# Cross-attention: the queries' weights split ahead, weighting between maxima, keys and values, and the first batch's latents alone at the beginning

## What was changed

In the kernel before, all eight tiles of latents are loaded, normalized, turned and kept; queries, keys and weights of a unit are split in one piece of 768 columns. The new kernel loads, normalizes and turns the two tiles of the first batch first, straight into the bank KQ; the other six are normalized by VectorE during the first unit's keys and turned, a batch at a time, at the beginning of the unit two ahead. The weights of queries and own keys (512 columns) are split on their own, two steps ahead of those of the context's keys. The queries of a unit are projected before the maxima of the unit before it are turned. The weighting of a step is divided and stands between the next keys and values, and in the last step between the scorings for the maxima. The first unit's last values stand between its last scorings. The splitting of the next batch's chunks comes four steps later.

The core of the diff:

```diff
         def chunk_due(u, d):
-            at = (u % PAIRS - 2) * STEPS + d - 3
+            at = (u % PAIRS - 2) * STEPS + d - 7
...
         def _(sp):
-            sp.dma_start(X1[:, :, :], x.rearrange("b (t p) d -> p (b t) d", p=P)).then_inc(x_loaded, 16)
-            sp.dma_start(bo_sb, bo.rearrange("(a d) -> a d", a=1).broadcast_to([P, D])).then_inc(x_loaded, 16)
-            sp.dma_start(wo_sb[:, :, :], wo.rearrange("(c p) n -> p c n", p=P)).then_inc(x_loaded, 16)
+            sp.dma_start(X1[:, 0:QT, :], x[0, :, :].rearrange("(t p) d -> p t d", p=P)).then_inc(x_loaded, 16)
...
             load_pair(0)
-            for c in range(CHUNKS):
+            load_chunk(0, 0)
+            load_values(0)
+            load_chunk(0, 1)
+            sp.dma_start(X1[:, QT:TT, :], x[1:B, :, :].rearrange("b (t p) d -> p (b t) d", p=P)).then_inc(rest_loaded, 16)
+            sp.dma_start(bo_sb, bo.rearrange("(a d) -> a d", a=1).broadcast_to([P, D])).then_inc(rest_loaded, 16)
+            for c in range(2, CHUNKS):
                 load_chunk(0, c)
-                if c == 1:
-                    load_values(0)
+            sp.dma_start(wo_sb[:, :, :], wo.rearrange("(c p) n -> p c n", p=P)).then_inc(rest_loaded, 16)
...
         def _(dve):
...
-            dve.wait_ge(x_loaded, 48)
-            norm.normalize(dve, 0, X1, xl)
...
+            dve.wait_ge(x_loaded, 16)
+            norm.normalize(dve, 0, X1[:, 0:QT, :], xl_first)
             split_own(0)
             split_q(0)
             for g in range(NG):
                 split_keys(0, g)
+                if g == 1:
+                    dve.wait_ge(rest_loaded, 48)
+                    norm_rest.prepare(dve, 0, X1[:, QT:TT, :])
                 for qt in range(QT):
                     if g >= 1:
                         reduce_max(0, g - 1, qt)
+                if 2 <= g < 5:
+                    for t in (2 * g - 4, 2 * g - 3):
+                        norm_rest.apply(dve, 0, X1[:, QT:TT, :], xl_next, t)
...
         def _(pe):
...
-            project_queries(0)
-            for g in range(NG):
+            pe.wait_ge(ident_ready, 1)
+            turn_own(0)
+            pe.wait_ge(setup, 3)
+            project_queries(0)
+            for g in range(NG - 1):
...
-            for qt in range(QT):
-                score_for_max(0, NG - 1, qt, 0)
+            project_keys(0, NG - 1, 0, 0)
+            for qt, j in enumerate(group_tiles(NG - 1)):
+                score_for_max(0, NG - 2, qt, 0)
+                project_values(0, j, 0)
+            score_for_max(0, NG - 1, 0, 0)
+            project_queries(1)
+            score_for_max(0, NG - 1, 1, 0)
             values = HG
             turn_maxima(0, values)

             for u, d in steps():
                 v = u + 1
                 following = v < U
+                weighed = step_tiles(d - 1)
                 if following and d == 0:
-                    project_queries(v)
                     project_keys(v, 0, v * NG * QT, values)
+                    if own_due(u, d) is not None:
+                        turn_own(own_due(u, d))
                 if following and d >= 1:
                     score_for_max(v, d - 1, 1, values)
                 for j in step_tiles(d):
                     score(u, j)
-                if following:
+                maxima = (v * NG + d) * QT + 1
+                if following and d < STEPS - 1:
                     score_for_max(v, d, 0, values)
...
+                    project_keys(v, d + 1, maxima, values)
+                    if d == 0 and u > 0:
+                        sum_probs(u - 1)
+                    for j in weighed[0:1]:
+                        weigh(u, j)
                     for c, j in v_due(u, d):
                         project_values(c, j, maxima)
                         values += 1
-                if d == 0 and u > 0:
-                    sum_probs(u - 1)
-                for j in step_tiles(d - 1):
-                    weigh(u, j)
...
+                    for j in weighed[1:2]:
+                        weigh(u, j)
+                elif following:
+                    weigh(u, weighed[0])
+                    score_for_max(v, d, 0, values)
+                    weigh(u, weighed[1])
+                    score_for_max(v, d, 1, values)
+                    weigh(u, HG - 1)
+                    for c, j in v_due(u, d):
+                        project_values(c, j, maxima)
+                        values += 1
+                    if u + 2 < U:
+                        project_queries(u + 2)
+                    turn_maxima(v, values)
```

More of the change, by code:

```diff
@@ L96, in __init__, with prepare @@
         self.per_call = 3 * n + self.STEPS
-    def normalize(self, dve, calls, x, out):
+    def prepare(self, dve, calls, x):
         n, done = self.n, self.done
@@ L120, in normalize, with apply, done_prepared @@
                                  ALU.mult).then_inc(done, 2)
[L121 to L124, removed]
+    def apply(self, dve, calls, x, out, t):
+        self.done_prepared(dve, calls)
+        dve.tensor_scalar(out[:, t, :], x[:, t, :], self.agg[:, t, 0:1], self.rstd[:, t:t + 1],
+                          ALU.subtract, ALU.mult).then_inc(self.done, 1)
+    def done_prepared(self, dve, calls):
+        dve.wait_ge(self.done, calls * self.per_call + 2 * self.n + self.STEPS)
+    def normalize(self, dve, calls, x, out):
+        self.prepare(dve, calls, x)
+        for t in range(self.n):
+            self.apply(dve, calls, x, out, t)
     def root(self, act, calls):
@@ L153, in cross_attention @@
         ctx_lo = sb("xa_ctx_lo", [P, DC, N2], F32R)
-        with nc.sbuf_tensor("xa_xl_T", [P, DC, B * N1], F32) as xl_T:
-            pass
-        own_lo = sb("xa_own_lo", [P, DC, B * N1], F32R)
+        xl_next = sb("xa_xl", [P, TT - QT, D])
+        own_lo = sb("xa_own_lo", [P, DC, N1], F32R)
         own_hi = sb("xa_own_hi", [P, DC, N1], F32R)
@@ L170, in cross_attention @@
         q_lo = sb("xa_q_lo", [P, 2, N1], F32R)
-        with nc.sbuf_tensor("xa_xl", [P, TT, D], F32) as xl:
-            pass
         k_hi = sb("xa_k_hi", [P, SLOTS, N1], F32R)
@@ L182, in cross_attention @@
         probs = sb("xa_probs", [P, RING, 2 * 2 * N1])
+        xl_first = probs[:, 0, 0:QT * D].rearrange("p (t d) -> p t d", t=QT)
         prob_sum = sb("xa_prob_sum", [P, 2 * 2 * N1])
@@ L189, in cross_attention @@
         x_loaded = sem("xa_x_loaded")
-        norm = Norm(sb, sem, "xa_norm", TT)
+        rest_loaded = sem("xa_rest_loaded")
+        norm = Norm(sb, sem, "xa_norm", QT)
+        norm_rest = Norm(sb, sem, "xa_norm_rest", TT - QT)
         setup = sem("xa_setup")
@@ L193, in cross_attention @@
         bias_added = sem("xa_bias_added")
[L194 to L195 removed]
+        own_turned = sem("xa_own_turned")
         own_hi_done = sem("xa_own_hi_done")
@@ L201, in cross_attention @@
         w_loaded = sem("xa_w_loaded")
+        wqk_hi_done = sem("xa_wqk_hi_done")
+        wqk_split = sem("xa_wqk_split")
         w_hi_done = sem("xa_w_hi_done")
@@ L262, in k_pieces, with own_due @@
             return [(at, 1, 0), (0, 1, 1)]
+        def own_due(u, d):
+            return u // PAIRS + 1 if d == 0 and u % PAIRS == 2 and u + 2 < U else None
         def v_due(u, d):
@@ L298, in load_values @@
             def load_values(c):
+                sp.wait_ge(wqk_split, max(1, 2 * c))
                 sp.wait_ge(w_split, max(1, 2 * c))
@@ L343, in split_chunk, with split_query_weights @@
                                    ctx_hi[:, :, at].bitcast(F32), ALU.subtract).then_inc(ctx_split, 1)
+            def split_query_weights(v):
+                pool.wait_ge(wqk_hi_done, v + 1)
+                pool.tensor_tensor(w_lo[:, 0:2, :, :].rearrange("p k c n -> p (k c n)"), w_raw[:, 0:2 * DC * P],
+                                   w_hi[:, 0:2, :, :].rearrange("p k c n -> p (k c n)").bitcast(F32),
+                                   ALU.subtract).then_inc(wqk_split, 1)
             def split_weights(v):
                 pool.wait_ge(w_hi_done, v + 1)
-                pool.tensor_tensor(w_lo[:, :, :, :].rearrange("p k c n -> p (k c n)"), w_raw,
-                                   w_hi[:, :, :, :].rearrange("p k c n -> p (k c n)").bitcast(F32),
+                pool.tensor_tensor(w_lo[:, 2, :, :].rearrange("p c n -> p (c n)"), w_raw[:, 2 * DC * P:],
+                                   w_hi[:, 2, :, :].rearrange("p c n -> p (c n)").bitcast(F32),
                                    ALU.subtract).then_inc(w_split, 1)
@@ L355, in split_values_weights @@
                                    ALU.subtract).then_inc(wv_split, 1)
+            split_query_weights(0)
             split_weights(0)
@@ L360, in _ @@
                 split_chunk(0, c)
-            pool.wait_ge(x_loaded, 48)
-            pool.wait_ge(norm.done, norm.tiles_done(0, TT))
+                if c == 5:
+                    split_query_weights(1)
+            split_weights(1)
+            pool.wait_ge(rest_loaded, 48)
```

(100 more changed lines are left out.)

14 lines of the change are left out of this document (4 added, 10 removed).

## The program it belongs to

```python
x = x + xattn(layernorm(x), ctx_1024, Wq1, Wk1, Wv1, Wk2, Wv2, Wo, bo)

def xattn(x1, x2, Wq1, Wk1, Wv1, Wk2, Wv2, Wo, bo):
    q = split_heads(x1 @ Wq1)
    k = concatenate([split_heads(x1 @ Wk1), split_heads(x2 @ Wk2)], axis=1)
    v = concatenate([split_heads(x1 @ Wv1), split_heads(x2 @ Wv2)], axis=1)
    attn = softmax(einsum('bihd,bjhd->bhij', q, k) * 64 ** -0.5)
    return einsum('bhij,bjhd->bihd', attn, v).reshape(B, 256, 512) @ Wo + bo
```

## Where the time went without the edit

| | before |
|---|---|
| median of 3 runs | 1687.1 us (1685.04 to 1692.69) |
| profiled execution: time / span | 1682.53 us / 1680.8 us |
| TensorE busy | 1475.6 us, 88% |
| VectorE busy | 1128.8 us, 67% |
| ScalarE busy | 711.3 us, 42% |
| GpSimd busy | 448.6 us, 27% |
| TensorE busy in 0 to 40 us | 19.29 us |
| TensorE busy in 200 to 1200 us | 933.35 us |
| TensorE busy in 1142 to 1190 us (last unit) | 39.49 us |

### One profiled run, no edit

The page is one execution under the profiler, slowest core; times in us unless marked ns, Lnnn a source line. Parts: engine busy times, 40 slices in busy tenths (PEclk is TensorE's granted clock), DMA queues, the critical chain, the costliest instruction groups (busy, mean ns, idle before and its releaser), DMA issues. The chain is left out here.

```text
span 1680.8 us, 29549 instructions
## 1 busy us (share of the span) xinstructions
PE 1475.6 (88%) x11988; PEld 1130.3 (67%) x11988; DVE 1128.8 (67%) x1287; ACT 711.3 (42%) x954; POOL 448.6 (27%) x270
## 2 busy tenths in 40 slices
PE   5999999999999999999999999999497787826996
PEld 4777776776776677677667777777264444526996
DVE  4587578557657855865876586486586899654663
ACT  3444344434434433343444344344336333223773
POOL 4300024000002400000230010000122999533885
PEclk9999999999999999999999999999799999967998
DMA  5000021000002100000210000000203900092333
GB/s 172 13 11 11 1 86 48 1 14 11 11 14 73 48 1 14 13 9 14 86 35 1 14 20 1 2 1 2 83 1 137 276 1 0 1 324 93 58 63 59
DMA packets 62371, 76.50 MB, mean 46 GB/s; under 512 B 6368, under 2 KB 47968, under 8 KB 61840
## 3 DMA queue, kind: packets, MB, share of 16 engines
q1 hardware_dynamic: 57152, 68.51, 13.3%
q0 software_dynamic: 5088, 6.11, 2.5%
HBM read 58.39 MB, written 17.25 MB: 45 GB/s over the span
## 5 line engine op out<-in xcount | busy, mean ns | idle before, releaser
L496 DVE TENSOR_REDUCE xa_maxes<-psum 128x2 f32<-128x1024 f32 (+1 forms) x288 | 332.5, 1161 | 268.9 <-PE psum L677 268.9
L422 ACT ACTIVATE xa_probs<-psum 128x1024 f32<-128x1024 f32 x272 | 269.1, 1026 | 325.4 <-PE psum L710 312.5
L517 DVE TENSOR_TENSOR xa_prob_sum<-xa_prob_sum,xa_probs 128x1024 f32<-128x1024 f32 x240 | 308.8, 1287 | 11.2 <-ACT xa_probs L422 10.4
L722 PE MATMUL psum<-xa_probs,xa_vals 128*64 128x256 f32 x2176 | 263.1, 385 | 2.2 <-DVE xa_heads_T L531 1.6
L722 PEld LDWEIGHTS psum<-xa_probs,xa_vals 128*64 128x64 f32 x2176 | 146.5, 136 | 92.7 <-issue 23.6
L347 POOL TENSOR_TENSOR xa_w_lo<-xa_stage,xa_w_hi 128x768 fp32r<-128x768 f32 x16 | 31.9, 1994 | 615.4 <-ACT xa_w_hi L382 615.4
L609 PE MATMUL psum<-xa_wv_hi,xa_ctx_hi 128*128 128x256 f32 x512 | 148.3, 290 | 21.2 <-DVE xa_maxes L496 18.4
L704 PE MATMUL psum<-xa_q_hi,xa_k_hi 64*128 64x256 f32 x1088 | 157.2, 285 | 0.6 <-issue 0.6
L708 PE MATMUL psum<-xa_q_hi,xa_k_lo 64*128 64x256 f32 x1088 | 155.1, 281 | 0.0
L710 PE MATMUL psum<-xa_neg_max,xa_ones 64*128 64x256 f32 x1088 | 154.7, 280 | 0.0
L706 PE MATMUL psum<-xa_q_lo,xa_k_hi 64*128 64x256 f32 x1088 | 154.5, 280 | 0.0
(11 more groups left out here) (319 smaller groups left out, 3013.1 us busy)
## 6 DMA issues: line engine op xcount, KB each, us to landing
xa_ctx_in<-in_ctxT_dram SPq DMA_DIRECT2D x32, 512.0 KB, 3.7
ex_slots<-mx_blank_tile SPq DMA_DIRECT2D x2, 4372.5 KB, 37.1
xa_stage<-in_L_xattn_Wk_dram SPq DMA_DIRECT2D x32, 128.0 KB, 2.4
xa_stage<-in_L_xattn_Wv_dram SPq DMA_DIRECT2D x16, 256.0 KB, 2.9
ex_raw<-in_L_ffn_w_gate_dram SPq DMA_DIRECT2D x8, 512.0 KB, 10.5
ex_raw<-in_L_ffn_w_up_dram SPq DMA_DIRECT2D x8, 512.0 KB, 10.9
ex_raw<-in_L_ffn_w_down_dram SPq DMA_DIRECT2D x8, 512.0 KB, 12.1
ex_xt<-ex_slots SPq DMA_DIRECT2D x15, 265.0 KB, 2.8
```

Source lines behind the costliest of these rows:

```text
L422: nc.scalar.activation(probs[:, n % RING, :], S[:, 2 * (n % 2):2 * (n % 2) + 2, :].rearrange("p h q -> p (h q)"), ACT.Exp, scale=HD ** -0. ...
L496: dve.tensor_reduce(maxes[:, qt, :, g:g + 1], max_banks(v, g, qt)[:, :, 0:group_keys(g)[1]], AX_X, ALU.max).then_inc(max_reduced, 1)
L517: dve.tensor_tensor(prob_sum[:, :], prob_sum[:, :], probs[:, n % RING, :], ALU.add).then_inc(summed, 1)
L722: i = pe.matmul(O[half[h], 0:N1], vals[:, 2 * j + t, lanes:lanes + HD], probs[:, n % RING, (2 * h + t) * N1:(2 * h + t + 1) * N1], start=( ...
```

## Forecast, written ahead of the run

TensorE was taken to set the pace of cross-attention, the first 1190 us. Savings of 6 + 5 + 26 = 37 us from 1687 gave 1650 us; 1653 us was predicted, since new waits are likelier than none, range 1637 to 1675.

## Timing with the edit

New time over old: 0.9836, so faster.

| | before | after |
|---|---|---|
| median | 1686.07 us (4 runs, 1684.53 to 1692.69) | 1659.48 us (4 runs, 1657.75 to 1661.31) |
| ratio to before | | 0.9836 (95%: 0.9816 to 0.9857) |
| profiled span | 1680.8 us | 1659.3 us |
| first matmul of the first projection | 23.71 us | 9.64 us |
| first unit's maxima negated and stored | 77.22 us | 77.83 us |

A forecast was written before the change was run, and what follows sets the result against it.

The forecast's parts named there:

- The beginning: Start of cross-attention: first projection at 10 to 11 us instead of 23.71, about 10 us remain, 4 given back; net 6 us.
- I charge 4 us: At the beginning: give-back because VectorE's normalizing of six later tiles waits for a load ending near 26 us; 4 us.
- The end of the first unit's projections: 70 to 76 us: interleaved last values and second unit's queries save 3 us idle, about 2 us slow clock; 5 us.
- The units: Sixteen units: moved weighting and earlier queries fill 60% of 44 us of TensorE waits; 26 us.
- The way to a slower kernel: Units: weighting ahead of scores delays exponentials, 0.3 us in some 140 steps, 42 us; 1718 us; chance of slower 0.05.

## Looking back

### Why the prediction was right in its time and wrong in two of its three terms

The prediction was 1653 us, from a sum of 6 us at the beginning, 5 us at the end of the first unit's projections and 26 us in the sixteen units, with 1637 to 1675 us as its range. The measured 1659.48 us lie in it. **The main cause of the measured 26.6 us is that TensorE's waits in the units were filled with weighting: with the weighting alone put back, the units took 15.0 us more. The second cause is the new preparation of the next batch's latents: 9.2 us stayed in three units with weighting and queries both put back, at most 1 us of them from the chunks' later place. Together with smaller parts the time between the first and the last unit's maxima fell by 27.1 us (1064.6 to 1037.5 us). The new beginning gave nothing: the first unit's maxima were stored at 77.83 us instead of 77.22 us.** That the time came so near is partly luck. Of 11 us forecast up to the first unit's maxima none came, and of the 26 us forecast from weighting and queries 14.8 us did; 12.2 us that nobody had forecast made up for more than half of what was missing.

*The beginning, forecast as 6 us: the step that failed is "I charge 4 us".* The first projection at 10 to 11 us was nearly right (9.64 us), and so were the 10 us that remain after the waits for loads and splits: the values of the latents started at 16.94 instead of 26.41 us. The 4 us that were charged for what is given back behind that were mis-sized. VectorE's normalizing of the six later tiles waited for a semaphore that counts the output weights too, queued behind all chunks. The forecast had them near 26 us, from 5.6 MB at 284 GB/s, which take 19.7 us; but SyncE issued these loads only from 9.00 us on, since it waits there for GpSimd's split of the first weights, done at 8.94 us. They released VectorE at 29.27 us, and its 3.9 us of work came on top, so that TensorE stood 8.72 us, not 4. Then the clock, which the forecast did not charge here: the granted clock was 0.50 from 30 to 34 us, in the idle stretch, and 0.62 from 34 to 40 us, with TensorE busy throughout. A lead of 8.5 us at the first chunk's keys became a lag of 1.1 us at the second pair of maxima, 9.6 us in place of the 4. With the wait narrowed to the tiles' own load the first unit's maxima came at 71.90 us, and the kernel took 1653.14 us, ratio 0.9783 (0.9767 to 0.9800) against 0.9836: 5.9 us of what was lost is that one semaphore.

*The end of the first unit's projections, forecast as 5 us.* Reduced maxima, the second unit's queries projected already, came 0.6 us after those of before, from a lag of 1.1 us: half a microsecond. TensorE's idle time from 70 to 78 us did fall, from 3.70 to 1.91 us, for 3 us forecast, but the second unit's queries took their place there. The slow clock that was to go stayed: granted 0.53 and 0.50 from 76 to 82 us; ahead of it TensorE worked only 1.02 of the 2 us from 74 to 76, and 1.43 of the next 2. The first interval of the units was 56.8 us against 56.3 us before, though it had one projection of queries fewer.

*The units, forecast as 26 us: near in size, in part by luck, and the mechanism right for the larger part.* The forecast was that weighting between the scorings for the maxima, keys and values, with the queries projected ahead of the turning, would fill 60% of 44 us of waits: 21.8 us for maxima ahead of projections, 14.1 us ahead of the scoring for the maxima, 8.4 us for split weights. With the weighting alone put back, the units took 15.0 us more, and the waits for VectorE's maxima ahead of projections, 4.4 us after the change, were 22.2 us again. With the weighting and the queries both put back the units took 14.8 us more. Of the 44 us only 5.4 us are left after the change, so far more than 60% was filled, but a new wait of 5.4 us for the values' store and longer busy time, below, took part of it back. The remaining 12.2 us are no matter of this order, and the forecast did not see them: 6.7 of the 14.1 us ahead of the scoring were three waits, of 2.24 to 2.26 us, behind the latents' preparation; with weighting and queries both put back they stayed away, the longest wait of that kind being 1.0 us. Of the 12.2 us, 9.2 us lie in three units, those in which the next batch's latents are prepared. In the kernel before, VectorE subtracted them from a stored copy, both inputs in SBUF, in 2.28 us late in the unit, beside GpSimd's splits, and TensorE then stood 2.26 us until the reduction behind it was done; after, they are turned into PSUM at the unit's beginning and subtracted in 0.69 us. When the chunks' split was put back too, these units stayed at 61.5 us, against 63.8 to 65.2 us before, so it was not GpSimd's schedule. The unit at the same place of the last batch, with no latents to prepare, changed from 60.4 to 60.3 us, which leaves the latents. How much of it is the subtraction's length, 2.28 against 0.69 us, and how much its move to the unit's beginning was not run. That the two inputs in SBUF are what made it slow was read from the traces and not run by itself: beside the same split of GpSimd's, from 828.16 to 831.18 us, VectorE subtracted 128x512 with one input in PSUM in 0.68 us. The Trainium skill, "SBUF — State Buffer", section "Who interferes with whom", states that a VectorE instruction with two SBUF inputs contends with a GpSimd instruction that reads SBUF, and one with at most one SBUF input, outside the 2-port perf modes, does not. The traces agree: 0.68 us with one input in PSUM and 2.28 us with both in SBUF for one shape, beside one split of GpSimd's.

*What the forecast did not weigh: the parts depend on each other.* It summed weighting and queries as if each filled its own waits. Splitting the queries' weights ahead and projecting them ahead of the turning gain nothing by themselves: with the old weighting the units took 1052.5 us with them and 1052.3 us without. But the new weighting needs them. In the old order, 24 matmuls of weighting stood between the last reduction and the turning, and hid both the reduction and GpSimd's split of the next weights; moved up, they leave that place empty. With queries late and the new weighting, TensorE waited ten times for split weights, 9.6 us, where with queries late and the old weighting it waited three times, 3.8 us, and at the turning seven times for the values' store, 5.5 us, and seven times for the maxima, 3.8 us, and the units took 22.0 us more (1059.5 us). So the new weighting shortened the units by 15.0 us with the queries ahead and lengthened them by 7.1 us with the queries late. Of the 22.0 us, 7.4 us are the queries' place (units 1044.9 us with the weights split ahead) and 14.5 us the late split.

*The way to a slower kernel, forecast at 1718 us,* was that weighting ahead of the scores delays exponentials. No wait of TensorE's matmuls for ScalarE's exponentials stands in the waits of the kernel after. Another give-back was there: TensorE's idle time between the first and the last unit's maxima fell by 34.6 us (50.2 to 15.6 us, the length less the busy time), and the stretch only by 27.1 us, so its busy time rose by 7.5 us. The divided weighting made it: the busy time of its matmuls over the whole kernel rose from 263.1 to 280.5 us with their number unchanged at 2176, and with the weighting alone put back it was 263.1 us again, and TensorE's busy time in the units 1012.0 instead of 1021.9 us. So the forecast's step from waits filled to time gained left out some 10 us. Why a divided group is busy for longer was not run.

### What to carry to other kernels

Work that is moved to fill a wait may have filled another where it stood: ask what it hid there, and put something in its place, as the queries here: with them the move gained 15.0 us, without them it lost 7.1 us. A head start is worth what is left of it at the next point where engines meet; here a semaphore that also counted a load the waiting engine does not read cost 5.9 us. And a gain is laid out by the kind of unit before its cause is named, as 21 of the 27 us lay in six of sixteen units.

### What the runs showed of the hardware that was not expected

A subtraction of 128x512 took 0.68 us with one input in PSUM and 2.28 us with both in SBUF, beside one and the same GpSimd subtraction, and sums of exponentials from SBUF took up to 2.27 us instead of 1.215 us there. With the later tiles waiting for their own load alone, TensorE worked 7.82 of the 8 us from 16 to 24 us and then stood 4.10 us, until 27.92 us; the granted clock was 0.66 from 24 to 30 us and 0.65 from 30 to 34. The weighting's 2176 matmuls were busy 263.1 us where a step's weighting stood in one piece and 280.5 us where it was divided, in four kernels each. The untouched part behind the cross-attention took 495 to 500 us in the profiles of eight kernels that are alike there.
